# Attention's stacked products on 64 rows in place of 48 or 50, and its 16 groups as straight code

### What is the reference?

```python
# x: 2 x 1024 x 512; first layer, attention: 32 heads of 16, 8 key/value heads (4 query heads share one)
xn = layernorm(x)
Q = apply_rope((xn @ Wq).reshape(2, 1024, 32, 16))
K = apply_rope((xn @ Wk).reshape(2, 1024, 8, 16))
V = (xn @ Wv).reshape(2, 1024, 8, 16)
scores = einsum('bkgtd,bksd->bkgts', Qh, Kh) / sqrt(16)      # causal: later keys are -inf
attn = softmax(scores)
out = einsum('bkgts,bksd->bkgtd', attn, Vh)
x = x + out @ Wo + ffn(xn)
# second layer: a sigmoid attention, and a mixture of 16 experts beside a shared one; not touched here
```

### Which lines change?

The products of `max_pair` and of `scores` now take all 64 rows of each half. In the key stack rows 32 to 63 of each half are set to 1.0 as before, and loads write over rows 32 to 47. In the query stack the same rows are now set to zero once. Because the maximum of an earlier group is left in rows 48 and 49, every load of a query stack also copies two zero rows there (one more transfer per half). GpSimd has more memsets, and the loads of groups 1 and 2 now wait for them first. Besides, `blocks` is called on every engine with all 16 groups as its first ones, so that no loop is left in attention. The arithmetic results and the order of the work are the same.

```diff
-            pad_stack(nc, r.k_stack0, s["padded"])
-            pool.wait_ge(s["padded"], 2)
+            pad_stacks(nc, r.q_stack0, r.k_stack0, s["padded"])
+            pool.wait_ge(s["padded"], 4)
...
+def pad_stacks(nc, q_stack, k_stack, padded):
 
     for j in range(2):
+        rows = slice(TILE * j + TILE // 2, TILE * (j + 1))
+        nc.gpsimd.memset(f32(k_stack[rows]), 1.0).then_inc(padded, 1)
+        nc.gpsimd.memset(f32(q_stack[rows]), 0.0).then_inc(padded, 1)
+
+
+def load_q_stack(sp, r, stack, b, kv, tc, loaded, zero=None):
 
     for j in range(2):
+        if zero is not None:
+            row = TILE * j + SHIFT_ROW
+            sp.dma_start(f32(stack[row:row + 2, :, tc * CH:(tc + 1) * CH]), zero).then_inc(loaded, 16)
...
             for g in range(1, NBUF):
+                sp.wait_ge(s["padded"], 4 * g + 1)
                 load_q(g, g, 0)
                 load_q(g, g, 1)
-                sp.wait_ge(s["padded"], 2 * g)
                 load_k(g, g)
...
-            blocks(sp, NG, step, 2, 5, NBUF)
+            blocks(sp, NG, step, NG, 0, NBUF)
...
+            nc.gpsimd.memset(zero[:], 0.0).then_inc(s["padded"], 1)
...
-                    pe.wait_ge(q0_in[par], 96 * loads)
+                    pe.wait_ge(q0_in[par], 128 * loads)
...
-                            qs[par][TILE * j:TILE * j + SHIFT_ROW, hp, tb * P:(tb + 1) * P],
-                            ks[par][TILE * j:TILE * j + SHIFT_ROW, sc * CH:sc * CH + w], start=(i == 0),
+                            qs[par][TILE * j:TILE * (j + 1), hp, tb * P:(tb + 1) * P],
+                            ks[par][TILE * j:TILE * (j + 1), sc * CH:sc * CH + w], start=(i == 0),
...
-                    rows = slice(TILE * j, TILE * j + ROWS)
+                    rows = slice(TILE * j, TILE * (j + 1))
...
-            blocks(pe, NG, step, 2, 2, NBUF)
+            blocks(pe, NG, step, NG, 0, NBUF)
```

More of the change, by code:

```diff
@@ L59 @@
 SHIFT_ROW = 3 * DH
-ROWS = SHIFT_ROW + 2
 class Buffers:
@@ L435, in step @@
                         sp.wait_ge(stored[i], 32 * TB // 2)
-                    sp.wait_ge(s["padded"], 2)
+                    sp.wait_ge(s["padded"], 4)
                     load_k_stack(sp, r, r.k_stack0, 0, 0, s["stack_in"])
@@ L448, in phase_project @@
     return s
-def pad_stack(nc, k_stack, padded):
+def pad_stacks(nc, q_stack, k_stack, padded):
     for j in range(2):
-        nc.gpsimd.memset(f32(k_stack[TILE * j + TILE // 2:TILE * (j + 1)]), 1.0).then_inc(padded, 1)
-def load_q_stack(sp, r, stack, b, kv, tc, loaded):
+        rows = slice(TILE * j + TILE // 2, TILE * (j + 1))
+        nc.gpsimd.memset(f32(k_stack[rows]), 1.0).then_inc(padded, 1)
+        nc.gpsimd.memset(f32(q_stack[rows]), 0.0).then_inc(padded, 1)
+def load_q_stack(sp, r, stack, b, kv, tc, loaded, zero=None):
     for j in range(2):
+        if zero is not None:
+            row = TILE * j + SHIFT_ROW
+            sp.dma_start(f32(stack[row:row + 2, :, tc * CH:(tc + 1) * CH]), zero).then_inc(loaded, 16)
         for part, half in enumerate((0, 0, 1)):
@@ L569, in phase_attention @@
         probs = [sb_(f"probs{i}", [P, G, CH]) for i in range(3)]
+        zero = sb_("zero_rows", [2, 2, CH])
         negmax = sb_("negmax", [P, 2, 2, 2, TB])
@@ L610, in load_q @@
                 b, kv = place(g)
-                load_q_stack(sp, r, qs[par], b, kv, tc, (q0_in, q1_in)[tc][par])
+                load_q_stack(sp, r, qs[par], b, kv, tc, (q0_in, q1_in)[tc][par], zero[:])
             def load_k(g, par):
@@ L641, in step @@
                     load_q(g + NBUF, par, 1)
-            blocks(sp, NG, step, 2, 5, NBUF)
+            blocks(sp, NG, step, NG, 0, NBUF)
         @block.gpsimd
         def _(pool):
+            nc.gpsimd.memset(zero[:], 0.0).then_inc(s["padded"], 1)
             for i in range(1, NBUF):
-                pad_stack(nc, ks[i], s["padded"])
+                pad_stacks(nc, qs[i], ks[i], s["padded"])
             def take_v(g, par):
                 nc.gpsimd.tensor_copy(v[par][:], r.V[:, bass.ds(g // HKV * TB, TB), g % HKV]).then_inc(s["v_ready"], 1)
-            pool.wait_ge(s["padded"], 2 * (NBUF - 1))
+            pool.wait_ge(s["padded"], 4 * (NBUF - 1) + 1)
             take_v(0, 0)
@@ L667, in step @@
                                             pattern=[[0, G], [1, P]], channel_multiplier=-1).then_inc(s["masked"], 1)
-            blocks(pool, NG, step, 2, 2, NBUF)
+            blocks(pool, NG, step, NG, 0, NBUF)
         @block.scalar
@@ L690, in step @@
                                              ACT.Exp).then_inc(s["exped"], 1)
-            blocks(act, NG, step, 2, 2, NBUF)
+            blocks(act, NG, step, NG, 0, NBUF)
             copy_o(NG - 1, 1)
@@ L776, in step @@
                             normalise(slot, on, g + later, n, 2 * (g + later) + n)
-            blocks(dve, NG, step, 2, 2, NBUF)
+            blocks(dve, NG, step, NG, 0, NBUF)
             at = ring_start(NG)
@@ L787, in max_pair @@
                     pe.wait_ge(k_in[par], 96 * loads)
-                    pe.wait_ge(q0_in[par], 96 * loads)
+                    pe.wait_ge(q0_in[par], 128 * loads)
                 if p == M_LATE and not (isinstance(g, int) and g == 0):
-                    pe.wait_ge(q1_in[par], 96 * loads)
+                    pe.wait_ge(q1_in[par], 128 * loads)
                 if len(pair) == 2:
```

### Where does the old version spend its time?

One profiled execution on the slowest core, in us unless ns is written; L12 is line 12 of the kernel. 1 busy time (PEld: TensorE's weight loads), 2 busy tenths in 40 slices (PEclk: granted clock), 3 DMA queues, 4 the chain that ended last, 5 costly groups with the idle time before them and its releaser, 6 DMA issues. The chain is left out here.

```text
span 1336.4 us, 23619 instructions
## 1 busy us (share of the span) xinstructions
PE 1168.4 (87%) x7578; PEld 819.1 (61%) x7578; DVE 821.0 (61%) x1412; ACT 554.7 (42%) x831; POOL 427.9 (32%) x540
## 2 busy tenths in 40 slices
PE   3899968999999998998999879879888589999797
PEld 2688845554455445444444357668677478988685
DVE  1566658667776786786785057637633057777477
ACT  1222200455654564564566723332433155655311
POOL 3343410011111111111111222111235478778563
PEclk9899965568986997997899979978999889999899
DMA  9122340011110111111110000040000279999645
GB/s 261 52 79 78 97 136 13 14 38 38 38 38 27 38 46 29 38 38 37 37 38 3 0 26 0 0 137 1 1 1 1 62 246 312 348 319 319 203 133 191
DMA packets 89772, 117.38 MB, mean 88 GB/s; under 512 B 25635, under 2 KB 51363, under 8 KB 89686
## 3 DMA queue, kind: packets, MB, share of 16 engines
q1 hardware_dynamic: 78406, 89.09, 21.0%
q0 software_dynamic: 8544, 24.67, 6.3%
q10 hardware_dynamic: 2736, 2.43, 0.7%
HBM read 80.44 MB, written 35.18 MB: 87 GB/s over the span
## 5 line engine op out<-in xcount | busy, mean ns | idle before, releaser
L707 DVE TENSOR_REDUCE negmax<-m_ps 128x1 f32<-128x512 f32 (+3 forms) x608 | 368.9, 657 | 116.7 <-PE m_ps L813 68.3
L689 ACT ACTIVATE probs<-s_ps 128x1024 f32<-128x1024 f32 (+3 forms) x384 | 289.8, 810 | 279.8 <-PE s_ps L825 279.7
L803 PE MATMUL m_ps<-k_stack,q_stack 48*128 48x512 f32 (+3 forms) x768 | 239.6, 487 | 42.0 <-DVE negmax L707 15.0
L803 PEld LDWEIGHTS m_ps<-k_stack,q_stack 48*128 48x128 f32 x768 | 115.9, 220 | 205.7 <-DVE negmax L707 147.7
L666 POOL TENSOR_SCALAR_AFFINE_SELECT probs<-probs 128x512 f32<-128x512 f32 x128 | 81.5, 637 | 493.8 <-ACT probs L689 493.8
L839 PE MATMUL o_ps<-probs,v_cur 128*32 128x512 f32 (+3 forms) x1536 | 186.6, 562 | 0.8 <-ACT o_sb L676 0.4
L825 PE MATMUL s_ps<-q_stack,k_stack 50*128 50x512 f32 (+3 forms) x768 | 138.1, 412 | 6.9 <-ACT probs L689 5.8
L1478 PE MATMUL bo_ps<-vb,gate 128*128 128x128 f32 x576 | 89.7, 296 | 19.7 <-POOL gate L1255 11.8
L1478 PEld LDWEIGHTS bo_ps<-vb,gate 128*128 128x128 f32 x576 | 81.2, 206 | 30.8 <-issue 15.0
L825 PEld LDWEIGHTS s_ps<-q_stack,k_stack 50*128 50x128 f32 x768 | 81.1, 217 | 30.5 <-ACT probs L689 25.5
L1276 ACT ACTIVATE gate<-bs_ps 128x512 f32<-128x512 f32 (+1 forms) x96 | 46.7, 491 | 111.8 <-PE bs_ps L1464 111.5
(11 more groups left out here) (263 smaller groups left out, 2383.3 us busy)
## 6 DMA issues: line engine op xcount, KB each, us to landing
AN<-in_ew_dram SPq DMA_DIRECT2D x93, 256.0 KB, 4.9
slot_y<-y_out SPq DMA_DIRECT2D x31, 512.0 KB, 5.2
q_stack<-qk_turned SPq DMA_DIRECT2D x192, 64.0 KB, 2.3
k_stack<-qk_turned SPq DMA_DIRECT2D x96, 64.0 KB, 2.3
qk_turned<-qkT_h SPq DMA_DIRECT2D x16, 320.0 KB, 2.6
qk_turned<-qkT_l SPq DMA_DIRECT2D x16, 320.0 KB, 3.1
Y<-in_X_dram SPq DMA_DIRECT2D x4, 1024.0 KB, 12.0
x_rows<-AN SPq DMA_DIRECT2D x1, 4096.0 KB, 13.8
```

Of the source, the lines that this page charges most:

```text
L689: nc.scalar.activation(probs[u % 3][:, 2 * hp:2 * hp + 2, off:], s_ps[hp][:, :, off:], ACT.Exp).then_inc(s["exped"], 1)
L707: nc.vector.tensor_reduce(out, wide, AX.X, ALU.max, negate=True).then_inc(s["drained"], 1)
L803: last[j] = nc.tensor.matmul(m_ps[(bank + j) % BANKS][:, i * w:(i + 1) * w], qs[par][TILE * j:TILE * j + SHIFT_ROW, hp, tb * P:(tb + 1) * ...
```

### What were the times without the change?

| | |
|---|---|
| median of three executions | 1341.84 us |
| the profiled execution's own time | 1338.16 us, span 1336.4 us |
| granted TensorE clock, mean of the span | 0.887 |
| TensorE busy (matmul) | 1168.4 us, 87% |
| VectorE, ScalarE, GpSimd busy | 821.0, 554.7, 427.9 us |
| first and last attention matmul | about 184 us and 769 us after the start of the span |
| instruction queue q8 | 60 packets, 0.98 MB |

### What was expected?

TensorE was taken to bound attention, with its granted clock as lever. Waits of 10 us, low clock of 41 us and prologue of 8 us made 59 us, 1283 us; with small overhead 1284 us, range 1264 to 1322 us.

### Faster or slower?

New time over old: 0.9525, so faster.

The kernel took 1283.43 us, the median of four executions (1279.75 to 1287.7), beside 1345.3 us for the kernel before in the same sitting. The ratio is 0.9525, with a 95% interval of 0.9448 to 0.9602: faster, by about 60 us.

The account below looks back on a forecast made before the run.

Parts of the forecast that it names:

- the prologue: Start of attention, 52 us at clock 0.50: claimed to shrink to about VectorE's 41.62 us, some 8 us.
- the clock and not the work: Attention's matmuls: 64 rows stream as many columns as 48; the granted clock moves, 234 matmuls per 36 us at 0.66, 294 at 1.00.
- the sum for the groups: Attention's groups: about 10 us from waits removed and about 41 us from full clock given back.
- 10 us of waits: TensorE's waits at the loop turns in attention: straight code was to remove about 10 us.
- 41 us for about 140 us of low clock: Attention's groups: 30% taken as lost over about 140 us of low clock; full clock gives back about 41 us.
- what the zero rows are needed for: Attention's products: 64 rows in place of 48, a third more of the array working, were to help keep the clock up.
- its rival: Attention: zero rows don't count, clock falls again; only 10 us less 2 us go, 1334 us; within 2% had chance 0.15.
- the additions: Added zero rows, memsets and instruction loads: claimed to lie off the path and cost perhaps 1 to 2 us.

### Why the total was right, and two of its steps were not

**The cause.** What made the kernel faster is above all the end of the loop on TensorE. Three times a turn of that loop left TensorE idle for about 3 us, 8.8 us together, with no engine to wait for; behind a turn the clock fell from 2.4 to 1.2 GHz and stayed there for about 27, 24 and 14 us, in which fewer products were done. With the groups written out on every engine and the products left at 48 and 50 rows, the kernel took 1289.77 us against 1335.34 us (ratio 0.9655, 0.9578 to 0.9732), 46 us of the gain of about 60 us. With the loop left on TensorE alone and the four other engines written out, nothing was gained (1343.57 against 1336.22 us), and with TensorE alone written out 31 us were (1305.03 against 1336.22 us, ratio 0.975, 0.964 to 0.9861). The turns aren't the only thing that lowers the clock: of about 148 us of low clock in the groups before, 65 us lay behind the three turns, 25 us were left over from the prologue, and 27 us followed two waits of 1.1 us for a key stack. Two stretches of 10 us each, from 326 and from 390 us on, began with no wait above 0.3 us in the ten microseconds before them.

In the kernel before, at a turn and behind it (us, then busy us and instructions of matmuls, weight loads, VectorE, ScalarE and GpSimd, granted clock, DMA share, GB/s), with the clock's return at the end:

```profile
414.00:417.00 3.00, 3.00 (x23) 1.64 (x26) 2.14 (x4) 1.16 (x2) 0.64 (x1) 0.50 0.38 111
...
432.00:435.00 3.00, 3.00 (x18) 1.70 (x18) 2.69 (x5) 2.42 (x3) 0.00 (x0) 0.50 0.10 22
...
438.00:441.00 3.00, 2.95 (x20) 1.20 (x16) 2.48 (x4) 1.94 (x2) 0.00 (x0) 0.97 0.10 29
441.00:444.00 3.00, 2.83 (x23) 1.30 (x22) 2.43 (x6) 1.94 (x2) 0.00 (x0) 1.00 0.00 0
```

The clock had been at 0.98 from 408 to 411 us, when TensorE was busy for 0.59 of the 3 us, and was at 0.50 from 411 to 438 us, with TensorE shown busy all the time from 414 us on. So the wait of 2.87 us is followed by 27 us of low clock. The Trainium skill, "TensorE: Matmul & The Clock Gate", Part 1, says that the clock is held low by default and that sustained matmul activity releases it. The first half agrees with this trace as far as the clock fell when TensorE stood idle. The second holds only if activity is more than an engine that the profile shows busy: here it was busy 3.00 of 3.00 us and stayed at 1.2 GHz.

**Right: it is the clock and not the work that moves.** The prediction took TensorE as the bound and its clock as the lever. In the groups the same 3745 matmuls took 534 us at a mean clock of 0.86 before and 476 us at 0.97 after. A group at full clock takes 30 us with 48 rows and with 64.

**Right in kind, a little small: the sum for the groups.** The prediction took 10 us of waits and 41 us for about 140 us of low clock at a loss of 30%, together 51 us. Measured are 58 us. Added up from stretches of 2 us, low clock lasted 148 us before and 33 us after, so 115 us less and not all of it. But a microsecond of it costs somewhat more than 30%. Below are one group each: two of the kernel with all groups written out and 48 rows, the first largely at low clock; then one at full clock of the kernel before, and one of the kernel with TensorE alone written out.

```profile
310.42:346.29 35.87, 35.18 (x246) 18.61 (x246) 25.25 (x46) 18.52 (x26) 5.37 (x9) 0.75 0.12 33
346.29:376.12 29.83, 28.63 (x246) 14.95 (x245) 24.95 (x47) 18.95 (x27) 5.43 (x9) 1.00 0.14 42
...
350.47:380.86 30.39, 29.20 (x246) 15.01 (x245) 24.94 (x47) 18.63 (x27) 5.44 (x9) 1.00 0.15 43
...
344.70:375.16 30.46, 29.26 (x247) 14.91 (x246) 24.95 (x47) 18.95 (x27) 5.42 (x9) 1.00 0.14 41
```

The first took 6.0 us longer than the second for (1 - 0.75) / 0.5 x 35.87 = 18 us of low clock, which is 34%, and 115 us at 34% are 39 us. TensorE's waits in the groups went down by 11 us, from 29 to 18: the three turns' 8.8 us went, and of the waits for key stacks 3.9 us, while those for ScalarE grew by 2.9 us. And where the four other engines have their loops, as in the last two rows, a group at full clock takes about 0.6 us more; that is some 6 us over the twelve groups of the loop, which the prediction didn't have. By this estimate 56 of the 58 us are accounted for.

**Wrong: the prologue.** The prediction had the prologue of attention shrink by 8 us, from 52 us to VectorE's 41.62 us of work, since 64 rows were to bring its clock up. It didn't change: 52 us at 0.50 with 172 and 173 matmuls, before and after. There TensorE has both halves of 64 rows filled and is shown busy for 45 us, and the clock is still low. VectorE, busy for 41.8 us, reduces one product after the other, and TensorE waited for it 20 times (6.6 us). The matmuls' ends are modelled in the profile, so their busy time there says little of how much the array works. The 8 us that were missing here and the 7 us too few in the groups cancelled. What follows attention took 4 us more than before, which the prediction didn't have either, and this was made up by its starting from the median of 1341.84 us, when the execution whose trace it reads took 1338.16 us. That 1284 us met 1283.43 us so closely is luck: the kernel before alone had medians of 1345.3, 1335.34 and 1336.22 us in three sittings.

**Wrong: what the zero rows are needed for.** The prediction had them as one of two causes and said in its rival that without them the clock would fall again and only 10 us less 2 us would go, 1334 us. But the written-out code with 48 and 50 rows kept full clock from about 330 to 590 us and took 1289.77 us. What the rows do could be seen only with the loop left in: 1318.98 against 1335.34 us, ratio 0.9861 (0.9774 to 0.9948), and behind the three turns the clock was low for about 14, 3 and 14 us in place of 27, 24 and 14. In the two traces with 64 rows in both kinds of products, the clock also came up after the prologue at 252 us, and at 258 to 262 us in all the others. On top of the written-out code no run resolves a gain of the rows: the written-out code took 1289.77 us, and with 64 rows in the products for the maxima alone 1285.59 us, with overlapping intervals. The product of the two parts' ratios, 0.9655 x 0.9861 = 0.952, is close to the ratio of the whole change, 0.9525. That isn't proof of a sum: the whole change took only 6 us less than the written-out code alone, and its ratio is against a kernel before that was 10 us slower in its sitting (1345.3 against 1335.34 us). How much of the last 1.3% is the rows' stays open.

**Right: the additions are off the path.** Written-out code with all added memsets and loads and products of 48 and 50 rows took 1286.43 us (ratio 0.9602), beside 1289.77 us (0.9655) without them, with overlapping intervals.

**Open.** Why writing out on TensorE also took away most waits for key stacks (5.5 us before, 1.7 us with TensorE alone written out, 5.1 us with the loop on TensorE alone), and how much writing out the other engines adds to it (1305.03 against 1289.77 us, intervals that overlap; the 0.6 us per group above would be some 6 us), wasn't settled. What starts the falls of the clock that have no wait before them is open too. Nor is it known what about a row of zeros the clock counts, if it does: products with other filler weren't tried.

### What carries over to other kernels?

Where TensorE bounds a stage and its clock isn't at 1.00 all through, look at what stands just before each fall: three loop turns of TensorE, 8.8 us of idle time, cost about 31 us here with what they did to the clock (1305.03 against 1336.22 us; the trace gives the same, 8.8 us and 34% of 65 us), three and a half times their own length. Write out first the loop of the engine whose clock it is, since writing out the others alone brought nothing. When a change has two parts that both seem to explain a forecast, price each part by itself, because a right total doesn't say which of them earned it.

### What did the runs show of the hardware?

- Between two turns of a loop on TensorE, whose turn holds three groups of some 246 matmuls each, TensorE stood idle for 2.8 to 3.1 us in the kernel before, and for 2.5 to 2.9 us with 64 rows or with the other engines written out, and waited for nothing that the profile shows. The loop's beginning and its end brought no such wait.
- The clock also fell behind waits of about 1 us: 1.2 us for a key stack at 307 us in the written-out code with 48 rows, followed by 0.50 from 309 us on, and 0.8 us at about 275 us in the kernel after, followed by 0.50 from 276 to 286 us. It didn't always: waits of 1.0 us at 454 and 557 us in the kernel before had no fall behind them.
- Low clock cost about a third of its length in these groups (18 us of it made a group of 29.83 us last 35.87 us).
